# Reordering the tensor engine's first steps of a 64-expert stage, and giving the vector engine other relu tiles

### What does this kernel compute?

```python
logits = xf @ Wr + br
topk_logits, topk_idx = jax.lax.top_k(logits, TOP_K)      # TOP_K = 2
gates = jax.nn.softmax(topk_logits, axis=1)
combine = jnp.zeros((T, E), xf.dtype).at[jnp.arange(T)[:, None], topk_idx].add(gates)
for e in range(E):                                        # E = 64
    h = jax.nn.relu(xf @ W1[e] + b1[e])                   # 64 -> 128
    y = h @ W2[e] + b2[e]                                 # 128 -> 64
    out = out + combine[:, e:e + 1] * y
```

### Which lines change?

Four edits. The logits go ahead of `first_layer(0)`. The turn of the gates follows `second_layer(0)` and stands ahead of `first_layer(2)`. First layers 2 to 5 and second layers 1 to 3 take another order: 2, 3, then pairs 1 and 2, then first layer 4, pair 3, first layer 5. The vector engine's four relus are those of tiles 9, 11, 13 and 15, ahead of its preparations for the last stage (route, mask, `ws_t`), and the exponential stands behind the first relu of ScalarE.

```diff
-DVE_RELUS = (13, 15, 17, 19)
+DVE_RELUS = (9, 11, 13, 15)
...
-GATE_STEP = 4
+GATE_STEP = 1
...
             dve.wait_ge(dma["late"], 16)
+            for n in DVE_RELUS:
+                dve.wait_ge(h_made, n // 2 + 1)
+                if n >= HELD:
+                    dve.wait_ge(out_made, (n - HELD) // 2 + 1)
+                V.tensor_scalar(hb[:, n % HELD, :], bank[Z_BANKS[n % QUAD]][:, :], b1_t[:, expert_of(n):expert_of(n) + 1], 0.0, ALU.add,
+                                ALU.max).then_inc(h_relu_dve, 1)
             kept(V.tensor_copy(route_f[:, :, :], route.rearrange("p (b y) -> p y b", b=B)))
...
-            for n in DVE_RELUS:
...
-            first_layer(0)
             pe.wait_ge(x2_kept, 2)
             for j in range(J):
                 last = mm(bank[Y_BANKS[TURN_PAIR]][:, j * E:(j + 1) * E], x2_one[:, j * P:(j + 1) * P], wr, start=True, stop=True)
             last.then_inc(logit_made, 1)
+            first_layer(0)
             first_layer(1)
             pe.wait_ge(dma["w2e"], 16)
             second_layer(0)
-            second_layer(1)
-            first_layer(2)
 
             pe.wait_ge(comb_ready, 1)
             for j in range(J):
                 last = nc.tensor.transpose(bank[Y_BANKS[TURN_PAIR]][0:D, j * P:(j + 1) * P], comb[:, j, :], ident)
             last.then_inc(c_turned, 1)
+            first_layer(2)
+            first_layer(3)
+            second_layer(1)
             second_layer(2)
+            first_layer(4)
             pe.wait_ge(c_kept, 1)
             second_layer(3)
-            for q in range(3, LEAD + 2):
-                first_layer(q)
+            first_layer(5)
             for i in range(4, E // 2):
                 second_layer(i)
```

### What did one profiled run look like?

The page is one execution under the profiler, slowest core; times in us unless marked ns, Lnnn a source line. Parts: engine busy times, 40 slices in busy tenths (PEclk is TensorE's granted clock), DMA queues, the critical chain, the costliest instruction groups (busy, mean ns, idle before and its releaser), DMA issues.

```text
span 155.1 us, 2339 instructions
## 1 busy us (share of the span) xinstructions
PE 147.3 (95%) x850; PEld 68.9 (44%) x850; DVE 94.7 (61%) x205; ACT 57.7 (37%) x108; POOL 15.1 (10%) x22
## 2 busy tenths in 40 slices
PE   6898999979999979999999999999999999999992
PEld 2145899854533223332333333284374544344442
DVE  0006134451647699999896887858915788288811
ACT  3034324725964636666546464902012200020001
POOL 5000005000004994000000000000000000000000
PEclk9999999999999999999999999999999999999999
DMA  4999999930001566577664334000000000000000
GB/s 149 368 354 242 240 317 437 423 127 0 0 2 34 181 211 200 175 206 209 206 207 177 132 131 142 2 0 4 0 0 0 0 0 0 0 0 4 0 0 34
DMA packets 8385, 19.05 MB, mean 123 GB/s; under 512 B 2419, under 2 KB 2803, under 8 KB 7990
## 3 DMA queue, kind: packets, MB, share of 16 engines
q1 hardware_dynamic: 8368, 18.90, 37.7%
q10 hardware_dynamic: 6, 0.01, 0.0%
HBM read 18.64 MB, written 0.26 MB: 122 GB/s over the span
## 4 chain that ended last, share of the span: by engine, by line
PE 81%; DMA 8%; DVE 6%; issue 2%; SPq 1%; ACT 1%; DVEq 0%
PE banks L882 18%; PE banks L790 17%; PE banks L781 16%; PE banks L694 5%; DMA wide<-in_patches 4%; PE banks L646 4%; PE banks L851 3%; DMA room<-gates_dram 2%; PE banks L652 2%; PE banks L829 2%; DMA gates_dram<-room 1%; PE banks L738 1%; PE banks L754 1%; DVE stats L488 1%; PE banks L866 1%
## 5 line engine op out<-in xcount | busy, mean ns | idle before, releaser
L437 ACT ACTIVATE hb<-banks,late 128x512 f32<-128x512 f32 x60 | 36.7, 688 | 25.6 <-PE banks L781 25.6
L781 PE MATMUL banks<-x_two,w_two 64*128 64x512 f32 x128 | 31.8, 615 | 0.2
L790 PE MATMUL banks<-hb,w2e 128*64 128x512 f32 x128 | 30.6, 603 | 1.0 <-DVE wide L581 1.0
L882 PE MATMUL banks<-wide,wr_t 128*128 128x512 f32 (+1 forms) x68 | 28.0, 571 | 0.2 <-DVE wide L621 0.2
L621 DVE SCALAR_TENSOR_TENSOR wide<-route_x,wide 128x512 f32<-128x512 f32 (+1 forms) x34 | 21.1, 658 | 8.4 <-ACT wide L458 3.3
L581 DVE TENSOR_TENSOR wide<-banks,room 128x512 f32<-128x512 f32 x31 | 21.2, 685 | 5.1 <-PE banks L790 4.4
L587 DVE TENSOR_TENSOR half<-half,wide 128x512 f32<-128x512 f32 x30 | 21.8, 727 | 1.0
L781 PEld LDWEIGHTS banks<-x_two,w_two 64*128 64x128 f32 x128 | 11.0, 185 | 19.6 <-issue 13.1
L882 PEld LDWEIGHTS banks<-wide,wr_t 128*128 128x128 f32 x68 | 12.7, 190 | 14.8 <-issue 11.8
L646 PE MATMUL banks<-zeros 128*128 128x512 bf16 x60 | 17.0, 414 | 1.3 <-POOL zeros L344 1.3
L790 PEld LDWEIGHTS banks<-hb,w2e 128*64 128x64 f32 x128 | 7.8, 136 | 21.7 <-ACT hb L437 12.9
(11 more groups left out here) (120 smaller groups left out, 105.9 us busy)
## 6 DMA issues: line engine op xcount, KB each, us to landing
room<-gates_dram SPq DMA_DIRECT2D x64, 128.0 KB, 3.1
w_two<-in_w SPq DMA_DIRECT2D x8, 256.0 KB, 11.5
w2e<-in_w2e SPq DMA_DIRECT2D x1, 2048.0 KB, 13.0
wr_t<-in_wr_t SPq DMA_DIRECT2D x1, 2048.0 KB, 17.3
wide<-in_patches SPq DMA_DIRECT2D x3, 512.0 KB, 6.1
w_qkvg<-in_qkvg SPq DMA_DIRECT2D x1, 1024.0 KB, 11.0
late<-in_late SPq DMA_DIRECT2D x1, 620.5 KB, 10.8
wo_rows<-in_wo_diag SPq DMA_DIRECT2D x4, 64.0 KB, 10.8
```

Of the source, the lines that this page charges most:

```text
L437: A(hb[:, s % HELD, :], bank[Z_BANKS[s % QUAD]][:, :], ACT.Relu, bias=b1_t[:, expert_of(s):expert_of(s) + 1]).then_inc(h_relu, 1)
L781: last = mm(bank[Z_BANKS[(2 * i + r) % QUAD]][:, :], w1_two[rows, i, :], x2_two[rows, :], start=True, stop=True)
L790: last = mm(bank[Y_BANKS[i % QUAD]][k * D:(k + 1) * D, :], w2e[:, k * E // 2 + i, :], hb[:, (2 * i + k) % HELD, :], start=True, stop=True)
L882: last = mm(acc[:, cols], wr_t[:, n, :], hm[:, n % 4, cols], start=False, stop=(e == NE - 1))
```

### How fast was the old version?

| what | before |
|---|---|
| time, median of 3 (lowest, highest) | 155.75 us (155.34, 155.85) |
| profiled execution: its own time, span | 156.89 us, 155.1 us |
| PE busy | 147.3 us, 95% of the span |
| DVE busy | 94.7 us, 61% |
| ACT busy | 57.7 us, 37% |
| chain that ended last: PE, DMA, DVE | 81%, 8%, 6% |

### What was expected?

TensorE was taken to bound the expert stage, so only its idle time could move: 1.2 us added less 1.4 us removed is -0.2 us, said as -0.3 us for hidden idle time, giving 155.45 us, range 154.9 to 156.1.

### What happened to the run time?

The edit cost 0.52% of the run time.

The kernel after takes 156.49 us (median) against 155.75 us: ratio 1.0052, 95% interval 1.0034 to 1.0071, so 0.8 us slower (0.53 to 1.11). The ratios leave out executions more than 1.5% above their kernel's fastest, and with them most, but not all, of those in which the clock fell for a while. From these three only the stage is read.

What follows compares the result with a forecast made beforehand.

Steps and rivals of the forecast that it cites:

- What the change costs: Expert stage: logits no longer cover the first relus; waits at first layer 1 and between first layers 2 and 3, 1.2 us.
- What it saves: Pairs 4 and 5: waits of 0.24 and 0.76 us for first products go, as gates start 1.9 us earlier; 1.0 us.
- The other saving: First layers 3, 4 and 5: 0.4 us of waiting for relus goes, since second layers stand between them.
- The sum: Expert stage: 1.2 us added less 1.4 us removed, -0.2 us; said as -0.3 us for old idle time modelled ends hide.
- nothing moves behind pair 5: Expert stage behind pair 5: TensorE is full there, so the gain should stay.
- The way to the other side: First layer 1 waits 1.5 us and products still hold a pair: about 156.3 us; slower by over 0.3% had chance 0.15.

Runs made afterwards that it cites:

- these three: Traces of the kernel before unchanged (0.9989), with the logits moved alone (1.0063), with TensorE's new order alone (1.0147); in them the clock falls behind the expert stage.

### Why was the prediction wrong?

The prediction was 155.45 us, 0.3 us faster; measured were 156.49 us, ratio 1.0052 (1.0034 to 1.0071), which is 0.8 us slower.

**What the change costs was sized rightly, and it is the main cause.** The prediction said that the logits no longer cover the first relus, so that TensorE waits 0.8 us at first layer 1 and 0.2 more in its second half, and some 0.2 between first layers 2 and 3: 1.2 us. The trace of the changed kernel has 0.73, 0.29 and 0.22 us, 1.24 together. The prediction left out one small term: pairs 0 and 3 now stand alone between other matmuls and take 1.01 us each, where two in a row take 1.87, 0.15 us more for both. With the logits moved ahead of the first layer and nothing else changed, the kernel became slower by 0.63% (0.23 to 1.03%), and its expert stage grew from 62.14 to 62.99 us, by 0.85; with the whole change the stage takes 63.09 us. The main cause of the slowdown is this wait of 1.02 us at first layer 1: TensorE has nothing to do between the matmuls of first layer 0 and the first relus, where the logits stood before.

**What it saves was the step that failed.** The prediction said that pairs 4 and 5 wait 0.24 and 0.76 us for the first products and that these waits go, 1.0 us. They stood in the one trace that was at hand (1.28 us there, read by starts), and ordinary executions hardly have them. In a second trace of the unchanged kernel the two pairs wait 0.11 us, and the stage takes 62.14 us and not 63.31; with what lies around it that makes a span of 153.9 us, and the median of 39 executions is 153.8, where the first trace has 155.1. When the kernel before read its gate rows from an input, and so did not wait for the gates to come back from DRAM, the two pairs waited for nothing and it became no faster (ratio 1.0014, 0.9972 to 1.0056). The first trace differed in two ways: the first product began 0.39 us later, measured from the stage's start, and VectorE's copy of it into the running sum, caught behind a GpSimd addition that had begun 0.34 us earlier, took 1.20 us and not 0.43. Together that moved the second product, for which pair 5 waits, by 1.17 us, which is the whole difference of the two stages. Why the gates landed later in that execution is not shown.

**The other saving was nearly right.** The relu waits of the three adjoining first layers, priced at 0.4 us, are 0.30 us in the second trace (6.06 us from 48.02 to 54.08, less three times 1.92).

**The sum.** Against the first trace the total comes out: it said -0.2 to -0.3 us, and from that trace to the one of the changed kernel the stage moved by -0.22 us. That is in part luck, since the old waits were together larger than priced (1.28 and 0.30 us for 1.0 and 0.4), about as much as the new ones with the lone pairs. Against the second trace it is 1.24 us of new waits and 0.15 for the lone pairs, less 0.11 and 0.30 of old waits: 0.98 us. The stages differ by 0.95 (62.14 to 63.09), inside the interval of the times, 0.53 to 1.11 us. That nothing moves behind pair 5 was right: from there to the end the stage takes 43.0 us in both traces of the kernel before and in that of the changed one.

**The sign was there to be seen.** The profiled execution took 156.89 us, its kernel's median was 155.75. An execution 1.1 us slower than usual had 1.1 us somewhere that the usual one hasn't, and the prediction took waits of just that size as what the change would save.

**The way to the other side** that was named, the wait at first layer 1 reaching 1.5 us because relu and exponential don't overlap, with products still holding a pair, is not what happened. That wait was as forecast; with the exponential moved back behind the fourth relu the stage got 0.2 us longer, since the turn of the gates then waits 0.29 us for the combine matrix; and no product held a pair.

**The VectorE part** of the change helps: with the new order but VectorE's relus and the exponential at their old places the kernel was 1.47% slower (0.72 to 2.21%), with a stage of 63.95 us. VectorE's relus account for 0.65 us of that: with them as in the change, and only the exponential at its old place, the stage takes 63.30 us.

### What carries over to other kernels?

Before a wait in a trace is priced as a gain, compare the profiled execution's own time with the median: where it is slower by about as much as the wait, take a second trace, for the wait may not be there as a rule. Here the wait that follows from the order of dependent instructions (matmul, relu, matmul) stood in all four traces with that order, 0.63 to 0.73 us at first layer 1; the one that follows from a transfer's landing and another engine's phase was 1.28 us in one trace of a kernel and 0.11 in the next. And look at what small independent work covers before it is moved: here 1.0 us of logits stood between a producer and the first consumer of its results, and moving them away cost 0.85 us.

### What did the runs show of the hardware that was not expected?

The same copy of 128x512 took 0.43 us when it began 0.05 us ahead of a GpSimd addition, and 1.20 us when it began 0.34 us behind the start of one. How long it took depended on when the addition ended: in the five traces in which it began during an addition it ended 0.27 to 0.29 us after that one's end. So in the first trace a gates' transfer that landed 0.4 us later cost 1.2 us: the delay was tripled by where it put the copy.
